# Opening of the attention by batches, a merged third layer, and more warm-up matmuls around two small networks

### What is the reference?

```python
x = x + 0.5 * ffn(layernorm(x))      # the first network ("a")
x = x + attention(layernorm(x))      # 16 heads of 8, 16 channels each
x = x + 0.5 * ffn(layernorm(x))      # the second network ("c")

def ffn(x):                          # exact GELU
    gf = global_net(mean of x over each batch)       # 128-64-32-1
    out = x
    for _ in range(3):
        tf = coupling_net(out)                       # 128-128-64-32-1, sigmoid
        coupling = 0.1 + r * (0.7 * gf + 0.3 * tf - 0.5) * 2
        out = out + coupling * twist(out)            # twist swaps and negates quarters of the row
    return out

def attention(x):                    # for each head h and channel w
    s = (Q c) @ (K c).T / sqrt(8)    # c = cos(phase_modulators[w, h])
    s = s * cos(KERR * s * s)
    acc += softmax(s) @ V * interference_weights[w]
    return (acc / 16) @ Wo + bo
```

### Which lines change?

- Opening: projection, split, maxima, turning and shifted scores go batch by batch, with other PSUM banks. The exponential table is loaded near the end of the first network, the channel factors are spread and kept during it.
- The first six exponential units (before: five) are computed in four pieces of one batch each (before: two of two batches).
- Third layer: one fp32 matmul of 64 output rows in place of two of 32; the last layer of the global net takes a broadcast single column.
- Warm-ups: 13 in place of 9 first ones, begun after one memset of a tile of ones; 3 and 1 after the first two steps of the first network; 4 ahead of the fourth layer of steps 2 and 6 of each network; 2 and 1 in the opening's projections. All read a tile that is one everywhere (before: one in four rows, else zero).
- Layer norm: the variance term is computed on VectorE instead of GpSimd, and in the first network the rows of the first two chunks are normalised right after their statistics.
- The last cell of the attention multiplies each of its two exponential units by itself, as it is done, in place of both together.

The diff, cut:

```diff
-WARM_START = 9
+WARM_START = 13
...
+        t = slice(k * ST, (k + 1) * ST)
+        dve.wait_ge(self.moments_ready, (k + 1) * ST)
+        self.nc.vector.tensor_scalar(self.variance[:, t], self.moments[:, t, 1], LN_EPS, float(self.over ** 2), ALU.add,
+                                     ALU.mult).then_inc(self.variance_ready, 1)
 
     def roots(self, pool, k):
         t, nc = slice(k * ST, (k + 1) * ST), self.nc
         pool.wait_ge(self.moments_ready, (k + 1) * ST)
-        nc.gpsimd.tensor_scalar(self.variance[:, t], self.moments[:, t, 1], LN_EPS, float(self.over ** 2), ALU.add,
-                                ALU.mult).then_inc(self.root_step, 1)
         nc.gpsimd.tensor_scalar(self.minus_mean[:, t], self.moments[:, t, 0], -1.0, 0.0, ALU.mult,
                                 ALU.add).then_inc(self.root_step, 1)
-        pool.wait_ge(self.root_step, 2 * k + 2)
+        pool.wait_ge(self.root_step, k + 1)
+        pool.wait_ge(self.variance_ready, k + 1)
...
+    WARM_RAMP = (3, 1)
+
+    WARM = {2: 4, 6: 4}
...
-        for c in range(ST):
-            ins = self.nc.tensor.matmul(self.s.psum[STRIP * c:STRIP * (c + 1), self.L3, 0:P],
-                                        col(self.s.params, "w3", c * STRIP, STRIP), self.s.h2[:, u % 2, :],
-                                        start=True, stop=True)
-        ins.then_inc(self.l3_ready, 1)
+
+        self.nc.tensor.matmul(self.s.psum[0:ST * STRIP, self.L3, 0:P], col(self.s.params, "w3"), self.s.h2[:, u % 2, :],
+                              start=True, stop=True).then_inc(self.l3_ready, 1)
 
     def layer4(self, pe, u):
-        pe.wait_ge(self.h3_ready, u + 1)
         if u:
             pe.wait_ge(self.tanh_ready, u)
+
+        keep_warm(self.nc, self.s, self.s.psum[:, self.L4, :], self.WARM.get(u, 0))
+        pe.wait_ge(self.h3_ready, u + 1)
...
+            if t == 8 and guard:
+                guard.spread(pe)
+            if guard and t < len(self.WARM_RAMP):
+                keep_warm(self.nc, self.s, self.s.psum[:, self.L4, :], self.WARM_RAMP[t])
...
+            if t == STEPS + 1 and exp_call is not None:
+
+                nc.scalar.activation(exp_call, s.minus_half[:, 0:1], ACT.Exp)
...
+                if k == 1:
+                    guard.factors(dve)
         if next_norm:
+            opening.split_parts(dve, 0)
             next_norm.normalise_vector(dve, CHUNKS - 1)
...
-    NATURAL = (0, 6, 2, 4)
-    SCORES = (6, 0, 0, 2)
-    TURNED = (0, 2)
-    VALUES = 4
+
+    PROJECTED = (0, 2, 4, 0)
+    SCORES = (6, 2, 4, 0)
+    VALUES = 6
...
+    def project(self, pe, b):
+        pe.wait_ge(self.ffn.ft_ready, STEPS + b + 1)
+        if b == 2:
+
+            pe.wait_ge(self.factors_ready, 1)
+        if b == 3:
+            pe.wait_ge(self.peak_ready, 1)
         for n, at in enumerate((GK, GQ)):
-            self.nc.tensor.matmul(self.psum[:, 2 * f + n, :], self.s.group(0, at, P),
-                                  self.s.ft[:, f * BANK:(f + 1) * BANK],
-                                  start=True, stop=True).then_inc(self.projected, 1)
-
-    def values(self, pe, f):
-        for t in range(f * TILES // HALVES, (f + 1) * TILES // HALVES):
+            self.nc.tensor.matmul(self.psum[:, self.PROJECTED[b] + n, 0:SEQ], self.s.group(0, at, P),
+                                  self.s.ft[:, b * SEQ:(b + 1) * SEQ], start=True, stop=True).then_inc(self.projected, 1)
...
     def natural_scores(self, pe, b):
-        pe.wait_ge(self.split, 2 * (b // BPH + 1))
-        if b == 1:
+        pe.wait_ge(self.split, 2 * b + 2)
+        keep_warm(self.nc, self.s, self.psum[:, self.PROJECTED[b], :], 1)
+        natural_scores(self.nc, self.s, self.pair(self.PROJECTED[b]), 0, b).then_inc(self.natural, 1)
+
+    def turn_maxima(self, pe, b):
+        pe.wait_ge(self.max_kept, b + 1)
+        for t in range(2):
+            ins = self.nc.tensor.transpose(self.psum[:, self.PROJECTED[b], t * P:(t + 1) * P],
...
-    def tensor(self, pe, guard):
+    def tensor(self, pe):
         ffn = self.ffn
-        guard.spread(pe)
         ffn.turn(pe, STEPS)
+        pe.wait_ge(self.s.groups_loaded, 16)
+        keep_warm(self.nc, self.s, self.psum[:, 0, :], 2)
+        self.project(pe, 0)
         ffn.turn(pe, STEPS + 1)
-        pe.wait_ge(self.s.groups_loaded, 16)
-        self.project(pe, 0)
+        keep_warm(self.nc, self.s, self.psum[:, 2, :], 1)
+        self.project(pe, 1)
         ffn.turn(pe, STEPS + 2)
+        self.natural_scores(pe, 0)
+        self.project(pe, 2)
         ffn.turn(pe, STEPS + 3)
-        self.values(pe, 0)
-        self.natural_scores(pe, 0)
+        self.turn_maxima(pe, 0)
         self.natural_scores(pe, 1)
-        self.project(pe, 1)
-        self.values(pe, 1)
-        self.turn_maxima(pe, 0)
         self.scores(pe, 0)
+        self.project(pe, 3)
+        self.turn_maxima(pe, 1)
         self.scores(pe, 1)
         self.natural_scores(pe, 2)
+        self.values(pe)
+        self.turn_maxima(pe, 2)
+        self.scores(pe, 2)
         self.natural_scores(pe, 3)
-        self.turn_maxima(pe, 1)
-        self.scores(pe, 2)
+        self.turn_maxima(pe, 3)
         self.scores(pe, 3)
         pe.wait_ge(self.st_kept, BATCH)
...
-    def scalar(self, act, table_call):
+    def scalar(self, act):
         ffn = self.ffn
         ffn.put(act, STEPS, False)
-        self.nc.scalar.activation(table_call, self.s.minus_half[:, 0:1], ACT.Exp)
+        self.high_parts(act, 0)
         ffn.put(act, STEPS + 1, False)
-        self.high_parts(act, 0)
+        self.high_parts(act, 1)
         ffn.put(act, STEPS + 2, False)
+        self.high_parts(act, 2)
         ffn.put(act, STEPS + 3, False)
-        self.high_parts(act, 1)
-        self.keep_turned_act(act, 0)
+        self.keep_turned(act, 0)
         self.keep_scores_act(act, 0)
-        self.keep_scores_act(act, 1)
-
-
-
-    def split_parts(self, dve, f):
+        self.high_parts(act, 3)
...
-    def vector(self, dve, guard):
-        guard.factors(dve)
-        self.split_parts(dve, 0)
+    def vector(self, dve):
         self.keep_maxima(dve, 0)
+        self.split_parts(dve, 1)
         self.keep_maxima(dve, 1)
-        self.split_parts(dve, 1)
+        self.split_parts(dve, 2)
+        self.keep_scores_dve(dve, 1)
+        self.keep_maxima(dve, 2)
+        self.split_parts(dve, 3)
         self.keep_values(dve)
-        self.keep_maxima(dve, 2)
+        self.keep_scores_dve(dve, 2)
         self.keep_maxima(dve, 3)
-        self.keep_turned_dve(dve, 1)
-        self.keep_scores_dve(dve, 2)
         self.keep_scores_dve(dve, 3)
...
-        act.wait_ge(self.opening.st_kept, BPH)
-        for turn in range(self.SPLIT):
-            self.exponentials(act, scale, turn, slice(0, BPH), False)
-        act.wait_ge(self.opening.st_kept, BATCH)
+        for b in range(BATCH):
+            if b + 1 < BATCH:
+                self.opening.keep_turned(act, b + 1)
+            act.wait_ge(self.opening.st_kept, b + 1)
+            for turn in range(self.SPLIT):
+                self.exponentials(act, scale, turn, slice(b, b + 1), b == BATCH - 1)
         for turn, (i, c) in enumerate(TURNS):
             pair, within = c // PAIR_CELLS, c % PAIR_CELLS
+            if turn < self.SPLIT:
+                continue
             if within == 0 and TURNS[turn - 1] != (i, c):
                 if pair:
                     act.wait_ge(self.work_used, bursts_before(i) + (place("st", (1, BPQ - 1), i == 0, i == BODIES - 1) + 1))
                 elif i:
                     act.wait_ge(self.work_used, bursts_before(i))
-            if turn >= SLOTS:
-                body, read = TURNS[turn - SLOTS]
-                act.wait_ge(self.cell_done, body * CELLS + (read + 1))
-            self.exponentials(act, scale, turn, slice(BPH if turn < self.SPLIT else 0, BATCH), True)
+            body, read = TURNS[turn - SLOTS]
+            act.wait_ge(self.cell_done, body * CELLS + (read + 1))
+            self.exponentials(act, scale, turn, slice(0, BATCH), True)
...
+        if (i, c) == (BODIES - 1, CELLS - 1):
+            assert not offloaded
+            for turn in (len(TURNS) - 2, len(TURNS) - 1):
+                slot = turn % SLOTS
+                n = slots.index(slot)
+                pe.wait_ge(self.exp_done, turn + 1)
+                for kc in range(2):
+                    for b in range(BPQ):
+                        ins = self.nc.tensor.matmul(self.psum[STRIP * b:STRIP * (b + 1), bank, n * SEQ:(n + 1) * SEQ],
+                                                    self.v_now[:, b, kc, h * HPP + jj, :], self.ex[:, slot, b, kc, :],
+                                                    start=False, stop=(kc == 1), skip_group_check=True)
+            ins.then_inc(self.cell_done, 1)
+            return
...
-            pe.wait_ge(opening.rows_set, 1 + HPG)
+            pe.wait_ge(s.warm_set, 1)
             keep_warm(nc, s, s.psum[:, ffn_a.L3, :], WARM_START)
             pe.wait_ge(s.first_loaded, 16)
```

(123 more changed lines are left out.)

7 lines of the change are left out of this document (4 added, 3 removed).

### Where does the old version spend its time?

How to read it: one execution, slowest core, us unless ns; L and a number is a source line. 1 busy time by engine, 2 the same in 40 slices (tenths; PEclk the granted TensorE clock), 3 DMA queues, 4 the chain that set the end, 5 groups by cost and what they waited for, 6 DMA issues and landing times.

```text
span 555.6 us, 8409 instructions; the slowest of 8 cores (539.0 to 555.6 us)
## 1 busy us (share of the span) xinstructions
PE 432.4 (78%) x3333; PEld 167.9 (30%) x3333; DVE 476.5 (86%) x633; ACT 473.6 (85%) x381; POOL 38.4 (7%) x105
## 2 busy tenths in 40 slices
PE   6999867988778689677777986767676766668897
PEld 3544532332222224122222232222221211114543
DVE  3446549899999999999999999999999999997544
ACT  3434469999999899999999999999999999993533
POOL 7313400000000000000000000000000000002210
PEclk7555858999899999999999999999999999999855
DMA  6000000000000000000000000000000000000001
GB/s 152 2 0 1 1 0 1 1 2 0 2 1 1 0 1 2 1 0 2 1 1 0 1 1 1 1 2 1 0 1 1 1 0 2 1 1 1 2 1 38
DMA packets 1911, 3.18 MB, mean 6 GB/s; under 512 B 208, under 2 KB 1488, under 8 KB 1872
## 3 DMA queue, kind: packets, MB, share of 16 engines
q1 hardware_dynamic: 1872, 2.64, 1.8%
HBM read 2.11 MB, written 0.52 MB: 5 GB/s over the span
## 4 chain that ended last, share of the span: by engine, by line
ACT 38%; issue 14%; DVE 11%; PE 9%; ACTq 4%; POOL 1%; DVEq 0%
ACT ex L1069 38%; ACTq L1067 4%; PE psum L317 2%; PE psum L1183 2%; DVE ex L1299 2%; DVE frac L1292 1%; DVE peak L1241 1%; DVE ex L1288 1%; PE psum L334 1%; PE psum L298 1%; PE psum L325 1%; DVE turned L1313 1%; PE psum L343 1%; DVE st L1255 1%; DVE bits L1280 1%
## 5 line engine op out<-in xcount | busy, mean ns | idle before, releaser
L1069 ACT ACTIVATE ex<-st 128x2048 f32<-128x2048 f32 (+1 forms) x240 | 424.4, 1861 | 8.7 <-DVE st L673 5.0
L1183 PE MATMUL psum<-ex,v_now 128*32 128x512 f32 x2048 | 248.6, 608 | 93.4 <-ACT ex L1069 90.1
L1183 PEld LDWEIGHTS psum<-ex,v_now 128*32 128x32 f32 x2048 | 55.8, 110 | 239.8 <-ACT ex L1069 156.4
L1292 DVE SCALAR_TENSOR_TENSOR frac<-frac,bits 128x2048 f32<-128x2048 f32 x21 | 48.0, 2288 | 0.4
L1299 DVE SCALAR_TENSOR_TENSOR ex<-ex,frac 128x2048 f32<-128x2048 f32 x21 | 48.0, 2288 | 0.3
L1288 DVE SCALAR_TENSOR_TENSOR ex<-frac 128x2048 f32<-128x2048 f32 x21 | 47.5, 2260 | 0.1
L1313 DVE STREAM_TRANSPOSE turned<-psum 128x512 f32<-128x512 f32 x64 | 44.8, 705 | 2.8 <-PE psum L1183 1.5
L1241 DVE TENSOR_REDUCE peak<-psum 128x4 f32<-128x1024 f32 x28 | 33.3, 1215 | 1.9 <-PE psum L702 1.9
L1255 DVE COPY st<-psum 128x1024 f32<-128x1024 f32 x28 | 33.1, 1216 | 0.0
L225 POOL TENSOR_SCALAR ln_variance_c<-ln_moments_c 128x2 f32<-128x2 f32 x4 | 0.8, 193 | 441.1 <-DVE ln_moments_c L220 440.9
L424 ACT ACTIVATE h<-psum,params 128x256 f32<-128x256 f32 x24 | 11.4, 474 | 19.5 <-PE psum L317 19.5
(11 more groups left out here) (169 smaller groups left out, 458.0 us busy)
## 6 DMA issues: line engine op xcount, KB each, us to landing
groups<-in_groups_dram SPq DMA_DIRECT2D x1, 656.0 KB, 7.4
x<-in_x_dram SPq DMA_DIRECT2D x4, 128.0 KB, 4.5
out_dram<-x SPq DMA_DIRECT2D x4, 128.0 KB, 1.8
params<-in_params_dram SPq DMA_DIRECT2D x1, 322.0 KB, 7.7
ex<-in_early_dram SPq DMA_DIRECT2D x1, 256.0 KB, 6.2
params<-in_params_dram SPq DMA_DIRECT2D x1, 190.0 KB, 5.4
params<-in_params_dram SPq DMA_DIRECT2D x1, 128.5 KB, 3.8
```

Source lines behind the costliest of these rows:

```text
L1069: ins = self.nc.scalar.activation(self.ex[:, slot, batches].rearrange("p b k q -> p (b k q)"), self.s.st[:, pair, c % HPP, batches].rearra ...
L1183: ins = self.nc.tensor.matmul(self.psum[STRIP * b:STRIP * (b + 1), bank, :], self.v_now[:, b, kc, h * HPP + jj, :], self.ex[:, slots[0]:sl ...
L1292: nc.vector.scalar_tensor_tensor(out=m, in0=m, scalar=QW, in1=power, op0=ALU.add, op1=ALU.mult).then_inc(self.pass_done, 1)
```

### How long did it take before?

| | before |
|---|---|
| time of the slowest core, 3 runs | 559.01 us median (556.93 to 559.27) |
| the profiled execution | 557.39 us |
| its span on the slowest core (core 2) | 555.6 us |
| spans of cores 0 to 7 | 549.3, 539.0, 555.6, 545.0, 547.4, 547.2, 548.2, 539.5 us |
| mean granted TensorE clock of cores 0 to 7 | 0.938, 0.966, 0.904, 0.929, 0.926, 0.924, 0.919, 0.963 |
| busy share of the slowest core | TensorE 78%, VectorE 86%, ScalarE 85%, GpSimd 7% |
| chain that ended last | ScalarE exponentials 38%, "issue" 14%, VectorE 11%, TensorE 9% |

### What happened to the run time?

| | before | after |
|---|---|---|
| time of the slowest core | 559.14 us median of 4 (556.93 to 559.30) | 543.38 us median of 4 (543.32 to 543.39) |
| the profiled execution | 557.39 us | 543.39 us |
| spans of cores 0 to 7 | 549.3, 539.0, 555.6, 545.0, 547.4, 547.2, 548.2, 539.5 us | 531.9, 537.6, 530.2, 531.6, 530.5, 531.8, 541.6, 531.6 us |

What follows compares the result with a forecast made beforehand. The prediction took TensorE at half clock to bound both networks, and a chain through all engines the opening. Its terms, 12 + 5 + 4.5 + 3.5 + 1 + 1 - 4 = 23 us, led from 559.0 to 536 us, range 525 to 549.

Steps and rivals of the forecast that it cites:

- The clock in the first network: First network: denser start, earlier second chunk and warm-ups bring most of it to full level, 8 steps at 1.48 us, about 12 us.
- The earlier rows of the second chunk: First network: expected, with denser start and warm-ups, to help bring the full clock level; part of the 12 us.
- The second network: Second network: every core but three fell back early, so only part of the level is held or regained, 5 us.
- where no core loses the level: Case that both networks hold the full level on all cores: some 526 us for the kernel.
- The merged third layer: Third layer of both networks: merging halves 0.64 us of matmuls, about 0.2 us a step, 4.5 us for 24 steps.
- The opening: Opening by batches: removes most of ScalarE's idle 5.04 us, 5 us with what starts earlier; 3.5 us in the sum.
- The 24 pieces of 0.54 us: Opening's shorter exponentials on ScalarE: expected to give back some 1.5 us of the opening's 5 us.
- The last cell: Last cell of the attention: the change there was expected to give 1 us.
- The earlier start: Start of the kernel: beginning earlier was expected to give 1 us.
- The price of 16 warm-ups: Inside the networks: 16 new warm-ups, 0.25 us each at full level, were expected to cost 4 us.

### Why was the prediction right on the main step and too high in the sum?

The forecast was 536 us, 23 us less than before; the kernel took 543.4, 15.8 us less, within the range of 525 to 549.

**The clock in the first network is the main cause, and was named.** TensorE ran the first network at half speed, and the term for getting the full level back was put at 12 us: 8 steps of 1.48 us. On the slowest cores of the two profiled executions the first network went from 46.9 to 32.0 us, 14.9 us less. The warm-ups bring it: the kernel before with the new warm-ups and their tile of ones alone took 544.5 us, and the tile alone, with the old number of warm-ups, brought nothing (560.6 us, with three small changes beside it). The new kernel without the added warm-ups in the networks and ahead of them, and with the old order of normalisation, took 551.7. The warm-ups at the start hold the level: without the four more first ones and the four after the first two steps, seven of eight cores fell to half speed at the start (37.8 to 45.5 us for the network against 31.7 to 32.9 on seven cores), and the kernel took 548.0 us. The earlier rows of the second chunk, named beside them, are not needed: with the old order all eight cores held the level in the profiled execution (534.7 us). Without the 16 warm-ups inside the steps the kernel took 554.3 us; there one core fell at the fourth step of the first network and stayed down (44.6 us).

**The second network: 5 us were forecast, the slowest core paid 0.5 more.** The step that failed is that a gain on most cores was taken for one of the slowest. The 4 warm-ups inside the steps do work: without them five cores of eight fell in the second network, in the kernel before and in each of three kernels that lack them; with them one of eight in the new kernel, and none to two in five others. But the time is that of the slowest core, and core 6 fell. Its timeline on TensorE, first layers (L326) and warm-ups (L712):

```profile
503.17 0.67 PE L326 MATMUL psum<-ft,params 128*128 128x256 f32 x2
506.20 1.20 PE L326 MATMUL psum<-ft,params 128*128 128x256 f32 x2
...
509.61 2.08 PE L712 MATMUL psum<-warm 128*128 128x512 f32 x4
...
522.71 1.20 PE L326 MATMUL psum<-ft,params 128*128 128x256 f32 x2
...
525.71 2.08 PE L712 MATMUL psum<-warm 128*128 128x512 f32 x4
...
527.86 1.20 PE L326 MATMUL psum<-ft,params 128*128 128x256 f32 x2
...
530.55 0.68 PE L326 MATMUL psum<-ft,params 128*128 128x256 f32 x2
```

It fell before the first four were reached (1.20 us at 506.20), stayed down behind them, and was back soon after the second four. That these give the level back is not sure: in the kernel with the old opening two cores with the same warm-ups stayed down to the end (44.7 and 44.8 us). Every one of the four executions of the new kernel had one core at 541.5 or 541.6 us (core 6 twice, core 2, core 0) and one to three at 536.7 to 537.7, which is what core 1 took in the profiled one after three slow steps in the first network (38.2 us); the cores that kept the level took 530 to 533. With the order of normalisation undone one execution had no core that fell and took 534.7 us, and with the third layer in two matmuls one took 533.7.

So where no core loses the level it takes about 534 us, not the 526 that was given for it; the 8 us between them are as much as the two terms below that gave nothing, the third layer (4.5) and the opening (3.5). The Trainium skill, page "TensorE: Matmul & The Clock Gate", Part 1, says that the gate's activity window runs freely and "doesn't reset when your kernel starts", so the point of a change varies from run to run. By that rule the core that loses the level would not be the same in every execution; the runs agree in that it was core 6, 6, 2 and 0 in four of them.

**The merged third layer: 4.5 us forecast, nothing measured.** The step that failed reads the busy time of four instructions (0.64 us) as time that halves with their number. (24 steps of 0.2 us would also be 4.8 us, not 4.5.) At half speed the third layer and what follows are 0.57 us apart before (46.32 to 46.89) and 0.62 us after (516.95 to 517.57); at the full level 0.34 us with two matmuls of 32 output rows and 0.36 with one of 64. So the two, which wrote different partitions of one bank, took no longer than the one: they ran side by side. The Trainium skill, page "TensorEngine Tiling (Array Packing)", Key Properties, says that different tiles of the array can execute in parallel; the trace agrees. A full-level second network took 30.3 us with either form.

**The opening: 3.5 us forecast, 0.9 lost on the slowest cores.** The step that failed is that the 5.04 us in which ScalarE waited would mostly go: from the first network to the last exponential ScalarE is idle 17.0 us against 17.4 before. The first exponential does start sooner, 13.0 us after the first network against 17.8. But the last scores are copied 27.6 us after it against 27.3 before: each of the last batches takes 5.9 us, from one row of maxima copied (56.79) to the next (62.65), at half speed, and two of its warm-ups, 0.7 us each, stand in that chain. Then the kernel has all six exponential slots filled at 69.88 us and must wait for the products of the first cell:

```profile
67.33 1.22 PE L720 MATMUL psum<-km,qs 32*128 32x256 f32 x8 [2.31 <-issue]
68.49 3.64 PE L1217 MATMUL psum<-ex,v_now 128*32 128x512 f32 x16
```

This gives the 2.65 us of idle ScalarE at 72.52, and 2.77 us follow at 82.61. The 24 pieces of 0.54 us in place of ten halves of 0.97 and one unit of 1.83 are 1.4 us more, as forecast (1.5), and the gain is gone. What the new opening does is another thing: it keeps the level in its first half. With the old one 2 to 5 cores needed 453 to 455.5 us to the last exponential; with the new one no core of the new kernel more than 451.8. In the kernel with the warm-ups alone that spread (450.4 to 455.0) is what the new opening would have taken away. With the old opening put back into the new kernel it took 551.9 us, 8.5 more: up to 4 us are this spread, 4.7 us more a second network that stayed down on two cores (44.8 us against 40.1), and the times of single cores fit both meeting on one core. The second network's code is the same there, so that part is not shown to be the opening's work; and the kernel with the warm-ups alone, with the old opening too, took 544.5.

**The last cell** was put at 1 us and gave 0.8: its last products are 1.07 us of matmuls where they were 1.92, and the stretch behind the last exponential is 7.8 to 7.9 us in every kernel that has it and 8.7 in the two that don't. The variance term on VectorE came with it in each of them and was not run apart. **The earlier start** was put at 1 us and gave none: on core 6 the normalised rows are there at 5.71 us, but the 13 first warm-ups run until 6.96, and the first rows are turned at 6.75 against 6.35 before. With 9 first warm-ups they are turned at 5.6 to 5.9 us on all cores: the four added ones take the gain back. **The price of 16 warm-ups** inside the networks was put at 4 us and is 3.3: a second network that keeps the level takes 30.3 us with its eight and 28.6 without.

Open stays why, with the warm-ups undone, all seven cores that had fallen in the first network came back by its seventh or eighth step in the profiled execution with the new opening (552.4 us; 551.7 in the median), and two of eight stayed down throughout in the profiled ones with the old one (551.5 us; 560.6 in the median) and before. In one execution of the first, of 557.6 us, four cores took as long as cores that stay down. It is not shown that a part of the change does that; the moment at which the gate looks may.

### What carries over to other kernels?

When a stage of small matmuls is bound by TensorE at half speed, look for what the clock did in the first microseconds and at each step behind them: 24 small warm-ups by themselves brought 14.4 of the 15.8 us by the medians. For the metric of a slowest core, count on how many cores a level is lost, not how much most of them gain, and price a change by the worst core that can remain. Before merging matmuls, take the distance from start to start in the timeline, not the busy sum; and when work is cut to start earlier, look for the next ring or queue that fills.

### What did the runs show of the hardware that was not expected?

TensorE can be busy without a gap and stay at the half level: before, core 2 had 5.00 us busy of 5.00 at 0.50 for window after window of both networks, with first layers of 1.20 us until the end of the first one. The Trainium skill, page "TensorE: Matmul & The Clock Gate", Part 1, lists a busy engine at 2.4 GHz; here the measurement decides.

The granted clock in the records can say 1.00 while the matmuls run at half speed. A window of core 1 before:

```profile
20.00:25.00 5.00, 5.00 (x25) 2.86 (x25) 1.96 (x10) 2.37 (x8) 0.90 (x5) 1.00 0.00 0
```

In the same window its first layer takes 1.22 us, and 0.68 at the full level 14 us later. The level is read from the duration of one known matmul, not from the clock's column alone.
